# A transposed table stored in runs of four keys, with the step moved from TensorE's read to ScalarE's read

## The edit

In a row of `scoredT` the order of the 4096 values goes from key, token to chunk of four keys, token, key within the chunk. A token's 32 keys were 32 single values 512 bytes apart; now they are eight runs of four values (16 bytes), 2048 bytes apart. ScalarE's copy of a fill read PSUM and wrote SBUF in order; now it writes in order and reads PSUM by token, then key, so with a step of 512 bytes. Shapes, counts and waits stay.

```diff
                         ins = mm(bank[1 + e][r * NKEYS:(r + 1) * NKEYS, o * NKEYS:(o + 1) * NKEYS],
                                  chosenT[t * RANKS:(t + 1) * RANKS, tok * NKEYS:(tok + 1) * NKEYS],
-                                 scoredT[t * RANKS:(t + 1) * RANKS, tok::P],
+                                 scoredT[t * RANKS:(t + 1) * RANKS].rearrange("p (c t b) -> p t c b", t=P, b=FILL)[:, tok],
                                  start=True, stop=True)
...
-                copy(scoredT[:, c * FILL * P:(c + 1) * FILL * P], bank[6 + c % 2]).then_inc(s.l0_mT, 1)
+                copy(scoredT[:, c * FILL * P:(c + 1) * FILL * P].rearrange("p (t b) -> p t b", b=FILL),
+                     bank[6 + c % 2].rearrange("p (b t) -> p t b", b=FILL)).then_inc(s.l0_mT, 1)
```

## The computation

```python
s1, i1 = jax.lax.top_k(sim1, K)
s2, i2 = jax.lax.top_k(sim2, K)
all_idx = (i1[..., :, None] * NKEYS + i2[..., None, :]).reshape(b, t, H, K * K)
all_sc = (s1[..., :, None] + s2[..., None, :]).reshape(b, t, H, K * K)
fs, pk = jax.lax.top_k(all_sc, K)
fi = jnp.take_along_axis(all_idx, pk, axis=-1)
hidden = jax.nn.gelu(jnp.einsum('btd,bthkd->bthk', xn, expert_down[fi]), approximate=False)
hidden = hidden * jax.nn.relu(fs)
return jnp.einsum('bthk,bthkd->btd', hidden, expert_up[fi])
```

## The kernel as it stood

| | before |
|---|---|
| time, median of 3 | 1237.02 us (1234.02 to 1240.55) |
| profiled execution, own time | 1239.49 us |
| its span | 1237.7 us |
| mean granted TensorE clock | 0.943 |
| TensorE busy | 1025.2 us (83%) |
| VectorE busy | 891.9 us (72%) |
| ScalarE busy | 513.4 us (41%) |
| GpSimd busy | 97.4 us (8%) |
| chain that ended last, by engine | PE 58%, DVE 17%, ACT 5% |
| chain, largest lines | L679 12%, L657 9%, L1212 4% |

### Its profile

How to read it: one execution, slowest core, us unless ns; L and a number is a source line. 1 busy time by engine, 2 the same in 40 slices (tenths; PEclk the granted TensorE clock), 3 DMA queues, 4 the chain that set the end, 5 groups by cost and what they waited for, 6 DMA issues and landing times.

```text
span 1237.7 us, 52597 instructions
## 1 busy us (share of the span) xinstructions
PE 1025.2 (83%) x23048; PEld 765.7 (62%) x23048; DVE 891.9 (72%) x3407; ACT 513.4 (41%) x1108; POOL 97.4 (8%) x86
## 2 busy tenths in 40 slices
PE   0566788989898989898989898989898988647995
PEld 0445566767666666666767676766666666324995
DVE  2284879797879787879797979797979784351663
ACT  0222334444353535454444445454545452313552
POOL 2000000000000000000000000000000000054765
PEclk9987989999899999999999999999999999766998
DMA  9200000000000000000000000000000000612442
GB/s 269 69 2 2 7 3 8 7 8 7 8 7 8 7 8 7 8 7 9 8 8 7 8 8 8 8 8 8 8 8 8 8 9 7 198 50 59 58 57 25
DMA packets 34949, 31.55 MB, mean 25 GB/s; under 512 B 4768, under 2 KB 29888, under 8 KB 34592
## 3 DMA queue, kind: packets, MB, share of 16 engines
q1 hardware_dynamic: 24976, 16.87, 4.7%
q0 software_dynamic: 7456, 9.46, 4.0%
q10 hardware_dynamic: 2288, 1.85, 0.6%
HBM read 16.75 MB, written 11.48 MB: 23 GB/s over the span
## 4 chain that ended last, share of the span: by engine, by line
PE 58%; DVE 17%; ACT 5%; issue 4%; POOL 3%; DMA 0%; DVEq 0%; SPq 0%; POOLq 0%; ACTq 0%
PE banks L679 12%; PE banks L657 9%; DVE scored L1212 4%; PE banks L699 3%; PE banks L484 3%; PE banks L504 3%; PE banks L454 3%; PE banks L803 3%; DVE scored L1221 3%; POOL xsorted L365 2%; PE banks L575 2%; PE banks L814 2%; PE banks L418 2%; PE banks L456 2%; PE banks L486 2%
## 5 line engine op out<-in xcount | busy, mean ns | idle before, releaser
L679 PE MATMUL banks<-scoredT,chosenT 64*32 64x32 f32 x8192 | 166.2, 258 | 7.8 <-issue 5.2
L1328 DVE TENSOR_REDUCE smax<-banks 128x6 f32<-128x768 f32 x128 | 119.1, 952 | 62.9 <-PE banks L458 62.9
L679 PEld LDWEIGHTS banks<-scoredT,chosenT 64*32 64x32 f32 x8192 | 152.5, 133 | 19.2 <-issue 15.7
L832 ACT ACTIVATE nmT<-banks 128x256 bf16<-128x256 bf16 x16 | 6.1, 384 | 371.3 <-PE banks L468 371.3
L657 PE MATMUL banks<-cst,scored 128*64 128x128 f32 x2048 | 139.3, 282 | 7.6 <-ACT scoredT L832 5.6
L699 PE MATMUL banks<-up,hid 32*64 32x128 f32 x4096 | 122.2, 275 | 24.8 <-DVE hid L1242 23.9
L657 PEld LDWEIGHTS banks<-cst,scored 128*64 128x64 f32 x2048 | 112.0, 139 | 38.6 <-issue 28.2
L699 PEld LDWEIGHTS banks<-up,hid 32*64 32x64 f32 x4096 | 117.3, 136 | 28.8 <-issue 28.7
L997 ACT ACTIVATE pT<-banks 128x768 f32<-128x768 f32 x128 | 103.5, 808 | 57.0 <-PE banks L488 56.3
L365 POOL DMA_INDIRECT xsorted<-scoredT,dest_u x31 | 29.8, 961 | 1084.2 <-DVE dest_u L1399 1075.0
L1221 DVE SCALAR_TENSOR_TENSOR scored<-scored,tau 128x256 f32<-128x256 f32 x256 | 104.0, 478 | 0.0
(11 more groups left out here) (192 smaller groups left out, 1752.0 us busy)
## 6 DMA issues: line engine op xcount, KB each, us to landing
xs<-xsorted SPq DMA_DIRECT2D x39, 65.0 KB, 1.8
xsorted<-hid POOLq DMA_DIRECT2D x5, 455.0 KB, 9.4
up<-in_L_ffn_expert_up POOLq DMA_DIRECT2D x4, 512.0 KB, 13.2
xn1rows<-xn SPq DMA_DIRECT2D x16, 128.0 KB, 1.8
out_dram<-xall SPq DMA_DIRECT2D x16, 128.0 KB, 2.0
scored<-in_L_ffn_w SPq DMA_DIRECT2D x1, 2048.0 KB, 9.2
xall<-in_L_attn_hidden_states SPq DMA_DIRECT2D x3, 640.0 KB, 29.2
QT<-nmT SPq DMA_DIRECT2D x96, 4.0 KB
```

The lines of the kernel that those rows point to most:

```text
L679: ins = mm(bank[1 + e][r * NKEYS:(r + 1) * NKEYS, o * NKEYS:(o + 1) * NKEYS], chosenT[t * RANKS:(t + 1) * RANKS, tok * NKEYS:(tok + 1) * N ...
L832: return act.activation(o, i_, ACT.Copy)
L1328: v.reduce_max(smax3[:, lo:hi + 1:hi - lo], banks[:, b:b + 2, 0:384].rearrange("p e (n k) -> p e n k", n=3), axis=AX_X).then_inc(s.l1_max, 1)
```

## Expected

The prediction took TensorE to bound a batch round. About 0.5 us saved on each of 64 placing batches made 32 us, with no change in ScalarE's copy: 1205 us, range 1175 to 1231.

## Timing with the edit

The kernel now needs 1.1% less time.

| | before | after |
|---|---|---|
| time, median of 6 | 1235.52 us (1231.99 to 1240.55) | 1223.90 us (1216.07 to 1226.27) |
| ratio to before | | 0.989, 95% interval 0.9852 to 0.9927 |
| profiled execution, own time | 1239.49 us | 1216.07 us |
| its span | 1237.7 us | 1214.3 us |
| mean granted TensorE clock | 0.943 | 0.918 |

The change gains 11.6 us by the medians, about a third of the 32 us forecast. The profiled execution of after is the fastest of its six, so the spans differ by 23.4 us, twice that. The code of after is one line longer behind ScalarE's copy: L1242 of before is L1243.

What follows compares the result with a forecast made beforehand.

Steps and rivals of the forecast that it cites:

- The step of the read is the limit of a batch: Placing matmuls (L679): reading single values 512 bytes apart, not the column count, makes a batch of 128 take 2.49 us.
- The batch falls to the pace of L628, 15.5 ns a pair, and not below, since the weight columns stay: Placing batches (L679): from 19.5 to 15.5 ns a matmul, about 0.5 us a batch, 64 batches, 32 us saved.
- The saving reaches the end because VectorE has idle time there: Scores between placing batches wait for VectorE's maxima, which have over 1 us idle there, so the 32 us should show.
- ScalarE's copy costs the same: Eight copies a round, 597 ns each, unchanged by stepped PSUM reads; if doubled, about half shows, 33 us lost over 16 rounds.

## Looking back

### Why the direction was right and the size wrong

The main cause: the change made the placing matmuls (L679) twice as fast, and TensorE then ran out of instructions. Its idle time before them in which it waited for nothing that the profile shows ("until issue") grew from 5.2 to 44.7 us; with half the instructions the same change of layout was worth 95.6 us, not 11.6. The prediction, 32 us saved and 1205 us, had the first half, too small, and missed the second. That the 1223.90 us lie inside its range of 1175 to 1231 is luck in part, for its errors cancel: the batches saved 36.7 us more than it allowed, and 39.5 us of pauses and 14.1 us of a slower multiplication, neither of which was in the sum, took that back and more.

- **The step of the read is the limit of a batch: right.** It was argued from a batch of L628 (the product with `expert_down`) that streams twice the columns, lying side by side, in less time. With half the instructions (each matmul streams the keys of two tokens, and the weights of every second token are left out) and the single values kept, a batch still took 2.44 us, and with runs of four 1.03 us: 2.4 against 1.0 ns a column in each of the four column groups (64 pairs of 64 columns over four groups). The Trainium skill, on its page "SBUF — State Buffer", section "Door 1: The DMA port swizzle", says that SBUF has lines of 16 bytes, that consecutive accesses to one line hit full bandwidth and that each access that crosses to a new line pays a penalty; four fp32 fill a line. By that, runs of four values should stream at full pace, and these numbers agree: 1.0 ns is also what a column of L628 takes (15.5 ns a pair, 64 columns, four groups).
- **The batch falls to the pace of L628, 15.5 ns a pair, and not below, since the weight columns stay: wrong.** It fell to 9.5 ns (1.22 us for 128 pairs, from 2.49). L628 streams 64 columns, and its pace was that of its columns, not of its weights: with 32 weight columns in both cases, a placing pair took 9.5 ns for 32 moving columns and 16.1 ns for 64. The saving inside the batches was 68.7 us of busy time over the execution (166.2 to 97.5), not 32.
- **The saving reaches the end because VectorE has idle time there: this step failed.** VectorE did not stop it; the rate at which TensorE gets its instructions did, which was not in the sum. The batches paused 1.8 to 3.8 us in a round, "until issue", in the round examined at places exactly 128 pairs apart, and over the execution this idle time grew from 5.2 to 44.7 us. At 9.5 ns a pair, 256 instructions are used up in 1.22 us, while in the paused stretch they came every 3.5 us. With the same columns in half the instructions the idle time before these matmuls was 3.0 us and the time 1123.29 us (1218.89 with single values); with twice the instructions both layouts took 1478 us. So in this stretch the time followed the number of instructions, and only with fewer of them did the layout show its 95.6 us.
- **The clock was not in the sum.** After the paused batches of the round examined it fell to 0.51 for most of the multiplication with `expert_up` that follows (L699), whose busy time over the execution grew from 122.2 to 136.3 us. In the two kernels with half the instructions and without the pauses it was 118.4 and 115.5 us. That the pauses bring it down is the likeliest reading, but they do not decide it alone: in a round with 2.7 us of pauses it stayed at 1.00. What else does is open.
- **ScalarE's copy costs the same: right.** 597 ns before and after.

The account of the two profiled executions, whose spans differ by 23.4 us: TensorE's busy time fell by 58.4 us (placing -68.7, multiplication +14.1, the projection L418 -5.3, others +1.5), and its idle time grew by 35.0 (pauses before the placing matmuls +39.5, waits on issue before L628 -5.1, waits for VectorE before L710 -5.5, others +6.1).

The prediction could have seen it. The 128 pairs of a batch before took 2.49 us and score matmuls lay between them, so 256 instructions were used up in some 3 us, close to the 3.4 to 3.8 us at which packets of 256 arrived in the same stretch, and some rounds already show waits on issue (5.2 us before the placing matmuls, 10.2 before L628).

### What to carry to other kernels

When matmuls are small, count instructions as well as columns: a stage that is already near the rate at which its instructions arrive gains little from faster data, and idle time "until issue" that recurs at a fixed count of instructions is the sign. Then look for a way to widen the matmuls first (more columns to one weight load) and mend the layout second; here the first made the second eight times as valuable, 95.6 us and not 11.6, though in a kernel that leaves out the weights of every second token, so that a version that computes the same result is not shown. For the fp32 operand that TensorE streams here, runs of 16 bytes in SBUF were enough, and a step put on ScalarE's PSUM read instead was free (597 ns a copy, before and after).

### What the runs showed of the hardware

- Instructions came to TensorE in packets of 256 (16.4 KB): leaving out 8192 took away 32 packets, adding 16,384 added 64. When it had run dry, the pauses ended 3.47 and 3.74 us apart, which is 27 to 29 ns for each pair of weight load and matmul, and 3.46 us apart in a kernel with twice the instructions at a granted clock of 0.50. In none of the six traces do two of these packets start less than 3.2 us apart. Which packet ends which pause is not marked in the trace.
- The Trainium skill, on its page "Runtime: NRT & Kernel Launch", section "Instruction fetch mechanics", has the same blocks of 256 instructions and calls the cost of crossing from one to the next mostly hidden. The size agrees; the cost was not hidden here, 0.34 to 1.32 us at a crossing in the round shown, and the measurement decides.
- Four column groups side by side took pairs of weight load and matmul at 9.5 ns apiece (32 weight columns, 32 moving columns, granted clock 1.00).
- An fp32 operand read by TensorE with a step of 512 bytes cost 2.4 ns a column and column group, in runs of four 1.0 ns (matmuls of 64 columns, granted clock 1.00).
